# The graph kernel's two program blocks joined into one, with waits on data and seven early loads

## The chip, the cores and the metric

The kernel runs on one core of one Trainium2 chip. Times are device microseconds of that core for one execution. The time of a kernel is the median of its timed runs. The profile is one further execution, taken by the hardware profiler; its times count from the start of its span.

## What is computed

Two graph layers over 50,000 nodes of 128 float32 features and 12,500 edges, sorted by target. Cut to what matters:

```
# layer 0: MLP on node and summed edge features
agg = segment_sum(edge_attr, dst)
h   = layer_norm(relu([x, agg, u] @ W1 + b1)) ; h = layer_norm(relu(h @ W2 + b2))
x1  = layernorm(x + h @ W3 + b3)
# layer 1: two sage convolutions, each with mean over the incoming edges
def sage(x, Wl, bl, Wr):
    mean = segment_sum(x[src], dst) / max(count, 1)
    out  = mean @ Wl.T + bl + x @ Wr.T ;  return out / max(norm(out), eps)
h   = relu(sage(x1, Wl0, bl0, Wr0)) ; h = relu(sage(h, Wl1, bl1, Wr1))
out = layernorm(x1 + h)
```

## The kernel before

The nodes are cut into 97 groups of 512 rows (128 partitions by 4 rows) and a tail of 336, the edges into 25 groups of 512. A group is one item of work, 256 KB. There are three program blocks. Each has one program per engine (SyncE issues the plain loads and stores, GpSimd the indirect ones), and a block ends at a barrier: no engine goes on to the next block before all engines have finished the one before.

The first block loads weights and prepares lists. It is not changed.

The second block is the first stage (L517 to L927 of the kernel before). It handles 123 items, nodes and edges mixed, the last 48 of them nodes and the tail. Each item passes through a software pipeline of ten places (twelve on SyncE): in "place" i an engine does its step k for item i-k; `run_phase` writes the places out, or puts equal ones in a loop. For each item the stage makes x1 (layer 0) and stores it in the DRAM table x1_table (in the profile x_table; SyncE, L555 to L561, place n+8). For a node item it also makes h1, the node part of the first convolution, and stores it in h1_table (in the profile h_table; L568 and L571, place n+11). The end of an item is long: x1 is turned (TensorE L682), copied (ScalarE L739), multiplied (TensorE L643, into PSUM bank 5 or 6), squared and summed (ScalarE L746), rooted (L700), inverted (VectorE L804) and scaled into one of the two h1 buffers (ScalarE L723). L723 waits until the store of the item two before, from the same buffer, has landed (semaphore h1_out). SyncE ends its program with waits until every x1 and h1 store has landed. The order of work of each engine is written by hand: its program runs strictly in order, and each DMA is a place in it.

The third block holds the merged later stages (L966 to L1240), 148 items in the order of `later`: four nodes, then node and "edge1" in turn 25 times, the rest of the nodes and the tail, then 25 "edge2" items. A node item loads `rows` from h1_table (SyncE L987, three buffers, a new one when TensorE has turned the item three before) and, one place later, `xg` from x1_table (L1000, six buffers); rows is turned (TensorE L1031), copied (ScalarE L1094), multiplied (L1067), squared and summed (ScalarE L1102), the residual xg is added by TensorE (L1077), and the row is normalised and stored in the output (SyncE L1014, for the tail L1011, place n+9). An edge1 item gets its rows from x1_table (SyncE L977) and its 512 messages from it by four indirect loads (GpSimd L1202, five and four places ahead, three buffers), sums them over runs of equal target (VectorE L1179) and stores a corrected h1 row. GpSimd then gathers messages for edge2 from h1_table (L1225) after all edge1 stores, and, after all node stores into the output have landed, scatters the edge2 results over them (L1238, 100 instructions).

The few lines that the change turns on, from the end of SyncE's first stage:

```
                run_phase(sp, S, DEPTH1 + 2, body)
                sp.wait_ge(counts_moved, 16 * 4)
                for s in range(3):
                    last = max(n for n in range(L1) if n % 3 == s)
                    sp.wait_ge(x1_out[s], stored1(last, 3))
```

Of the kernel before, what the change touches and what calls it, by code (L numbers as in the profile page):

```python
# [20 lines left out]
ALU = mybir.AluOpType  # L21
ACT = mybir.ActivationFunctionType
# [90 lines left out]
def build(nc, A, out):  # L113
# [19 lines left out]
    with ExitStack() as ctx:  # L133
# [378 lines left out]
        with nc.Block() as block:  # L512
            @block.sync
            def _(sp):
                def body(at):
                    n = at.i
                    if S.kind(n) is not None:  # L517
                        if S.kind(n) == "edge":
                            e = (n % 6) // 3
                            k = at.value(lambda i: S.upto(i, "edge") - 1)  # L520

                            at.wait(sp, compared, lambda i: S.upto(i, "edge") - 2)
                            size = E - (EG - 1) * G if n == 3 * EG - 1 else G
                            first = at.value(lambda i: (S.upto(i, "edge") - 1) * G)
                            sp.dma_start(src_row[:, e, 0:size], row_of(A["src"], first, size)).then_inc(src_row_in[e], 16)
                            at.wait(sp, ea_turned, lambda i: S.upto(i, "edge") - 2)
                            if n == 3 * EG - 1:
                                for j in range(-(-size // P)):
                                    some = min(P, size - j * P)
                                    sp.dma_start(ea[0:some, e, j, :], A["edge_attr_128"][first + j * P:first + j * P + some]).then_inc(ea_in[e], 16)  # L530
                            else:
                                sp.dma_start(ea[:, e], A["edge_attr_128"][0:(EG - 1) * G].rearrange("(g j p) f -> g p j f", p=P, j=J)[k]
                                             ).then_inc(ea_in[e], 16)
                        else:
                            at.wait(sp, xb_done, lambda i: i - 5)
                            dst = xg[:, n % 6].rearrange("p j f -> p (j f)")
                            if S.kind(n) == "tail":
                                sp.dma_start(dst[0:TAIL], tail_rows(A["x"])).then_inc(x_in[n % 6], 16)
                            else:
                                k = at.value(lambda i: S.upto(i, "node") - 1)  # L540
                                sp.dma_start(dst, node_rows(A["x"], k)).then_inc(x_in[n % 6], 16)
                    if at.i == 9:
                        assert at.reg is None
                        sp.wait_ge(parts_ready, 1)
                        sp.dma_start(inv_line, span_g[0:EG, :]).then_inc(counts_moved, 16)
                        sp.wait_ge(pick_ready, 5)
                        for part in range(3):
                            sp.dma_start(inv3[32 * part:32 * part + EG, :], inv_parts[0:EG, part]).then_inc(counts_moved, 16)
                    n = at.i - 8
                    if S.kind(n) is not None:  # L550
                        at.wait(sp, x1_done, lambda i: i - 7)
                        at.wait(sp, x1_out[n % 3], lambda i: stored1(i - 11, 3))
                        of = x1[:, n % 3].rearrange("p j f -> p (j f)")
                        if S.kind(n) == "tail":
                            sp.dma_start(tail_rows(x1_table), of[0:TAIL]).then_inc(x1_out[n % 3], 16)  # L555
                        elif S.kind(n) == "edge":
                            k = at.value(lambda i: S.upto(i - 8, "edge") - 1)
                            sp.dma_start(edge_rows(x1_table, k), of).then_inc(x1_out[n % 3], 16)
                        else:
                            k = at.value(lambda i: S.upto(i - 8, "node") - 1)  # L560
                            sp.dma_start(node_rows(x1_table, k), of).then_inc(x1_out[n % 3], 16)  # L561
                    n = at.i - 11
                    if S.kind(n) in NODES:
                        at.wait(sp, h1_done, lambda i: S.upto(i - 11, *NODES))
                        at.wait(sp, h1_out[n % 2], lambda i: stored1(i - 13, 2, NODES))
                        of = h1[:, n % 2].rearrange("p j f -> p (j f)")
                        if S.kind(n) == "tail":
                            sp.dma_start(tail_rows(h1_table), of[0:TAIL]).then_inc(h1_out[n % 2], 16)  # L568
                        else:
                            k = at.value(lambda i: S.upto(i - 11, "node") - 1)  # L570
                            sp.dma_start(node_rows(h1_table, k), of).then_inc(h1_out[n % 2], 16)  # L571
                run_phase(sp, S, DEPTH1 + 2, body)
# [8 lines left out]
            @block.tensor  # L581
            def _(pe):
                def nodes(n):
                    return S.upto(n, *NODES)

                def body(at):
                    n = at.i - 3
                    if S.kind(n) is not None:
                        at.wait(pe, r1T_done, lambda i: i - 2)
                        at.wait(pe, z2_done, lambda i: i - 3)  # L590
                        for j in range(J):
                            mm = pe.matmul(bank[2][:, j * F:(j + 1) * F], r1T[:, n % 2, j * F:(j + 1) * F], w2c, start=True, stop=True)  # L592
                        mm.then_inc(y2_ready, 1)
                    n = at.i - 1
                    if S.kind(n) is not None:
                        edge = S.kind(n) == "edge"
                        at.wait(pe, xT_done, lambda i: i)
                        at.wait(pe, r1_done, lambda i: i - 1)
                        if edge:
                            at.wait(pe, agg_done, lambda i: S.upto(i - 1, "edge"))  # L600
                        pe.matmul(bank[1][:, :], ones3[:, :], on_all(bias_rows[:, 1]), start=True, stop=False)
                        for j in range(J):
                            to = bank[1][:, j * F:(j + 1) * F]
                            mm = pe.matmul(to, xT[:, n % 2, j * F:(j + 1) * F], w1x, start=False, stop=j == J - 1 and not edge)  # L604
                            if edge:
                                sums = aggT[:, (n % 6) // 3, j * F:(j + 1) * F]
                                mm = pe.matmul(to, sums, w1e, start=False, stop=j == J - 1)
                        mm.then_inc(y1_ready, 1)
                    if at.i == 1:
                        pe.wait_ge(ends_ready, 1)  # L610
                        pe.transpose(bank[7][:, 0:P], ends, identity[:, :]).then_inc(ends_done, 1)
                    n = at.i - 2
                    if S.kind(n) is not None:
                        at.wait(pe, r1_done, lambda i: i - 1)
                        at.wait(pe, r1T_done, lambda i: i - 2)
                        at.wait(pe, r2T_done, lambda i: i - 4)
                        for j in range(J):
                            mm = pe.transpose(bank[3][:, j * F:(j + 1) * F], r1[:, n % 2, j, :], identity[:, :])
                        mm.then_inc(r1_turned, 1)
                    n = at.i  # L620
                    if S.kind(n) is not None:
                        if S.kind(n) == "edge":
                            at.wait(pe, xd_in[(n % 6) // 3], lambda i: 16 * J * ((S.upto(i, "edge") + 1) // 2))
                        else:
                            at.wait(pe, x_in[n % 6], loaded1)
                        at.wait(pe, x1T_done, lambda i: nodes(i - 8))
# [639 lines left out]
```

## Time and profile before

| | |
|---|---|
| median of 3 runs | 1307.8 us (1307.09 to 1308.7) |
| the profiled execution's own time | 1307.55 us |
| its span | 1305.8 us |
| busy: TensorE matmul, VectorE, ScalarE, GpSimd | 87%, 79%, 79%, 63% of the span |
| first stage | to about 787 us |
| later stages | from 789 us |

The shares are means over stages with different limits. The span is 1.75 us shorter than the execution's own time, and that time lies inside the spread of the runs. A timeline row gives start, duration, engine, line, operation, output and inputs, and in brackets how long the engine had been idle and what ended it. A row of a table by stretches gives the stretch, its length, the busy time of each engine with its instruction count, the granted TensorE clock, the share of the 16 DMA engines in use and GB/s.

### The profile page before, as it was taken

The numbers are of one execution on the slowest core, as the hardware profiler recorded it, in microseconds if no ns is written. First come the engines' busy times: TensorE is split into PE (matmuls) and PEld (weight loads), VectorE is DVE, ScalarE is ACT, GpSimd is POOL, SyncE is SP. The second block draws the span as 40 slices with busy tenths as digits, with TensorE's granted clock in tenths as the row PEclk, the third lists the DMA queues.
The fourth block names the chain that finished last, engine by engine and source line by source line (L and its number), as shares of the span: only waits on it lengthen the run. The fifth ranks groups of instructions, "written<-read, shape, count | busy, mean of one in ns | idle before, by whom it ended". The sixth has DMA issues, their size and how long they took to land. (4 is left out here: it accounts for less than half of the span.)

```text
span 1305.8 us, 36238 instructions
## 1 busy us (share of the span) xinstructions
PE 1138.9 (87%) x9138; PEld 1028.0 (79%) x9163; DVE 1028.1 (79%) x3189; ACT 1030.2 (79%) x4093; POOL 828.8 (63%) x847
## 2 busy tenths in 40 slices
PE   1499999999999999999999977999999899899900
PEld 1399999999999999999999966888866666688700
DVE  3499999999999999888888854888867777799810
ACT  0267887777887778999999985888899999988810
POOL 1457878888888875655666646777437773027775
PEclk9999999999999999999999997999999999999955
DMA  2434444444444433444443337899899999887510
GB/s 65 171 90 142 151 149 149 145 145 144 153 150 147 149 124 129 140 144 140 143 138 138 130 113 227 272 283 271 263 325 322 328 321 313 286 274 239 159 46 29
DMA packets 139122, 236.55 MB, mean 181 GB/s; under 512 B 20138, under 2 KB 34957, under 8 KB 138920
## 3 DMA queue, kind: packets, MB, share of 16 engines
q1 hardware_dynamic: 126248, 210.84, 49.2%
q0 software_dynamic: 12800, 24.85, 6.8%
q8 instruction: 30, 0.49, 0.2%
q14 instruction: 44, 0.36, 0.1%
HBM read 140.39 MB, written 96.54 MB: 181 GB/s over the span
## 5 line engine op out<-in xcount | busy, mean ns | idle before, releaser
L905 POOL TENSOR_TENSOR x<-v,ln_raw 128x512 f32<-128x512 f32 x123 | 128.9, 1048 | 159.1 <-DVE inv L804 156.9
L763 DVE BATCH_NORM_STATS2 ln_raw<-results 128x6 f32<-128x256 f32 x492 | 182.6, 419 | 4.3 <-ACT results L717 4.2
L1067 PE MATMUL bank<-wbuf,x1T 128*128 128x128 f32 x1184 | 182.4, 277 | 1.3 <-issue 1.3
L1067 PEld LDWEIGHTS bank<-wbuf,x1T 128*128 128x128 f32 x1184 | 169.8, 194 | 7.0 <-issue 1.9
L913 POOL TENSOR_TENSOR xb<-xg,bias 128x512 f32<-128x512 f32 x123 | 160.2, 1302 | 6.8 <-PE bank L629 6.8
L1238 POOL DMA_INDIRECT out_dram<-results,out_idx x100 | 98.7, 987 | 102.5 <-DMA out_dram<-x 72.3
L1102 ACT ACTIVATE junk<-bank 128x128 f32<-128x128 f32 x592 | 157.0, 300 | 0.0
L604 PE MATMUL bank<-wbuf,results 128*128 128x128 f32 x984 | 143.7, 277 | 0.0
L811 DVE SCALAR_TENSOR_TENSOR results<-bank,inv,bias 128x128 f32<-128x128 f32 x492 | 138.5, 344 | 5.7
L820 DVE SCALAR_TENSOR_TENSOR v<-bank,inv,xb 128x128 f32<-128x128 f32 x492 | 137.8, 343 | 4.8 <-PE bank L636 2.2
L604 PEld LDWEIGHTS bank<-wbuf,results 128*128 128x128 f32 x984 | 137.5, 194 | 4.6
L908 POOL TENSOR_TENSOR x<-x,inv 128x512 f32<-128x512 f32 x123 | 127.9, 1040 | 18.6 <-POOL x L905 16.1
L1225 POOL DMA_INDIRECT results<-h_table,row_idx x100 | 99.6, 996 | 59.9 <-issue 30.2
L1102 ACT ACTIVATION_READ_ACCUMULATOR junk<-bank 128x1 f32 x592 | 136.9, 234 | 0.0
L1031 PEld LDWEIGHTS bank<-identity,rows 128*128 128x128 f32 x592 | 73.3, 142 | 75.8 <-issue 64.2
L636 PE MATMUL bank<-wbuf,r 128*128 128x128 f32 x984 | 130.8, 276 | 2.2 <-ACT r L734 2.2
L592 PE MATMUL bank<-wbuf,results 128*128 128x128 f32 x984 | 130.3, 276 | 2.1 <-DVE results L811 1.9
L1077 PE MATMUL bank<-xg,identity 128*128 128x512 f32 x246 | 126.0, 595 | 3.2 <-DVE bank L1141 3.2
L1202 POOL DMA_INDIRECT ea<-x_table,idx_now x100 | 100.5, 1005 | 39.6 <-issue 22.2
L883 POOL DMA_INDIRECT xg<-in_x_dram,idx_now x100 | 102.7, 1027 | 35.8 <-POOL idx_now L893 16.7
L636 PEld LDWEIGHTS bank<-wbuf,r 128*128 128x128 f32 x984 | 120.0, 192 | 2.7 <-ACT r L734 2.6
L592 PEld LDWEIGHTS bank<-wbuf,results 128*128 128x128 f32 x984 | 119.6, 192 | 2.8 <-issue 2.3
(186 smaller groups left out, 3143.6 us busy)
## 6 DMA issues: line engine op xcount, KB each, us to landing
x_table<-x SPq DMA_DIRECT2D x122, 256.0 KB, 2.0
h_table<-results SPq DMA_DIRECT2D x122, 256.0 KB
rows<-h_table SPq DMA_DIRECT2D x122, 256.0 KB
xg<-x_table SPq DMA_DIRECT2D x122, 256.0 KB
xg<-in_x_dram SPq DMA_DIRECT2D x97, 256.0 KB, 2.7
out_dram<-x SPq DMA_DIRECT2D x97, 256.0 KB
inv_count<-inv_line SPq DMA_DIRECT2D x27, 256.0 KB, 4.5
rows<-x_table SPq DMA_DIRECT2D x25, 256.0 KB
```

The lines of the kernel that those rows point to most:

```text
L592: mm = pe.matmul(bank[2][:, j * F:(j + 1) * F], r1T[:, n % 2, j * F:(j + 1) * F], w2c, start=True, stop=True)
L604: mm = pe.matmul(to, xT[:, n % 2, j * F:(j + 1) * F], w1x, start=False, stop=j == J - 1 and not edge)
L636: mm = pe.matmul(bank[4][:, j * F:(j + 1) * F], r2[:, n % 2, j * F:(j + 1) * F], w3c, start=True, stop=True)
L763: ins = V.bn_stats(ln_raw[:, at.i % 2, layer, pair, :], row_pair(of, pair))
L811: ins = V.scalar_tensor_tensor(out=z2[:, n % 2, j, :], in0=bank[2][:, j * F:(j + 1) * F], scalar=inv[:, par, j:j + 1], in1=bias2[:, :], op ...
L820: ins = V.scalar_tensor_tensor(out=v3[:, n % 2, j, :], in0=bank[4][:, j * F:(j + 1) * F], scalar=inv[:, par, 4 + j:5 + j], in1=xb[:, n % 3 ...
L905: Q.tensor_tensor(x1[:, n % 3], v3[:, n % 2], on_rows(ln_part(1 - at.i % 2, 1)[:, 2]), ALU.subtract).then_inc(x1_centred, 1)
L908: Q.tensor_tensor(x1[:, n % 3], x1[:, n % 3], on_rows(inv[:, at.i % 2, 8:12]), ALU.mult).then_inc(x1_done, 1)
L913: Q.tensor_tensor(xb[:, n % 3], xg[:, n % 6], bias3[:, :, :], ALU.add).then_inc(xb_done, 1)
L1067: mm = pe.matmul(zb[:, j * F:(j + 1) * F], x1T[:, n % 2, j * F:(j + 1) * F], wr, start=k == EARLY, stop=j == J - 1 and k not in EDGES)
L1077: pe.matmul(bank[2 + n % 6][:, :], identity[:, :], xg[:, n % 6].rearrange("p j f -> p (j f)"), start=False, stop=True, skip_group_check=Tr ...
L1102: nc.scalar.activation(junk[:, j, :], bank[2 + n % 6][:, j * F:(j + 1) * F], ACT.Square, accum_out=ssq[:, n % 2, j:j + 1]).then_inc(ssq_re ...
```

## The change

The second and the third block become one block: each engine's program of the first stage (now a function first_sync, first_tensor, ...) is called at the head of its program of the later stages, and there is no barrier between. What the barrier guaranteed is now waited for where the data or the buffer is used. SyncE's waits for all stores move to place 5 of its later stages. In place 131 of its first stage (the ninth after the last item's number, behind the store of h1 of item 119 and ahead of those of items 120, 121 and 122) SyncE issues seven loads of the later stages: rows of items 0 to 2 from h1_table and, after a wait for the last xb_done, xg of items 0 to 3 from x1_table; the later stages then skip these loads. The other engines get the waits shown. VectorE's list row_idx signals a semaphore of its own in place of a link of a chain. Everything else of both stages is the same but for indentation; the moved bodies are left out here.

```diff
-        with nc.Block() as block:
-            @block.sync
-            def _(sp):
+        def wait_x1_stored(eng):
+            for s in range(3):
+                last = max(n for n in range(L1) if n % 3 == s)
+                eng.wait_ge(x1_out[s], stored1(last, 3))
+        def wait_h1_stored(eng):
+            for s in range(2):
+                last = max(n for n in range(L1) if n % 2 == s)
+                eng.wait_ge(h1_out[s], stored1(last, 2, NODES))
+        AHEAD, AHEAD_X = 3, 4
+        def first_sync(sp):
                 def body(at):
...
+                if at.i == L1 + 8:
+                    assert at.reg is None and set(later.kinds[:AHEAD_X]) == {"node"}
+                    for m in range(AHEAD):
+                        sp.dma_start(rows[:, m].rearrange("p j f -> p (j f)"), node_rows(h1_table, m)).then_inc(rows_in[m], 16)
+                    sp.wait_ge(xb_done, L1)
+                    for m in range(AHEAD_X):
+                        sp.dma_start(xg[:, m].rearrange("p j f -> p (j f)"), node_rows(x1_table, m)).then_inc(res_in[m], 16)
...
                 run_phase(sp, S, DEPTH1 + 2, body)
-                sp.wait_ge(counts_moved, 16 * 4)
-                for s in range(3):
-                    last = max(n for n in range(L1) if n % 3 == s)
-                    sp.wait_ge(x1_out[s], stored1(last, 3))
-                for s in range(2):
-                    last = max(n for n in range(L1) if n % 2 == s)
-                    sp.wait_ge(h1_out[s], stored1(last, 2, NODES))
...
-                        link(V.tensor_copy(row_idx[:, :, :], fsel[:, 1]))
+                    V.tensor_copy(row_idx[:, :, :], fsel[:, 1]).then_inc(listed_rows, 1)
...
             @block.sync
             def _(sp):
+                first_sync(sp)
                 def body(at):
+                    if at.i == AHEAD_X + X1:
+                        sp.wait_ge(counts_moved, 16 * 4)
+                        wait_x1_stored(sp)
+                        wait_h1_stored(sp)
-                    if k is not None:
+                    if k is not None and n >= AHEAD:
...
-                    if k in FULL:
+                    if k in FULL and n >= AHEAD_X:
...
             @block.tensor
             def _(pe):
+                first_tensor(pe)
+                left = {1: (z2_done, L1), 2: (r2T_done, L1), 3: (v3_done, L1), 4: (h1_done, NG + 1), 6: (ranks_out, EG)}
                 def body(at):
                     n = at.i
+                    if n == 0:
+                        pe.wait_ge(x1T_done, NG + 1)
+                    if n in left:
+                        pe.wait_ge(*left[n])
+                    if n == 3:
+                        pe.wait_ge(agg_done, EG)
+                        pe.wait_ge(r1_done, L1)
...
             @block.scalar
             def _(act):
+                first_scalar(act)
+                act.wait_ge(z_ready, NG + 1)
                 def body(at):
+                    if at.i == 6:
+                        wait_x1_stored(act)
+                        act.wait_ge(x1_turned, NG + 1)
...
             @block.vector
             def _(dve):
+                first_vector(dve)
+                for read in (y1_ready, y2_ready, y3_ready):
+                    dve.wait_ge(read, L1)
...
+                    if at.i == 6:
+                        wait_x1_stored(dve)
+                        dve.wait_ge(x1_turned, NG + 1)
...
             @block.gpsimd
             def _(pool):
+                first_gpsimd(pool)
+                pool.wait_ge(listed_rows, 1)
+                pool.wait_ge(ea_turned, EG)
+                wait_x1_stored(pool)
...
                 wait_edges_stored(pool)
+                wait_h1_stored(pool)
+                for read in (r1_turned, z2_turned):
+                    pool.wait_ge(read, L1)
```

## Rows read from the trace of the kernel before

**Rows 1.** The page, TensorE's clock and DMA share in 40 slices of 32.6 us.

```profile
PEclk9999999999999999999999997999999999999955
DMA  2434444444444433444443337899899999887510
```

**Rows 2.** The chain of work that ended last, in time: start, us, what.

```profile
1161.40 3.81 DMA out_dram<-x
...
1166.14 1.02 POOL out_dram L1238
```

**Rows 3.** The page's costliest groups, GpSimd's scatters: busy, mean ns | idle, releaser.

```profile
L1238 POOL DMA_INDIRECT out_dram<-results,out_idx x100 | 98.7, 987 | 102.5 <-DMA out_dram<-x 72.3
```

**Rows 4.** Busy time by stretches of 30 us: edge1 stage, node stage.

```profile
815.00:845.00 30.00, 29.06 (x214) 24.86 (x213) 26.41 (x65) 26.51 (x134) 21.59 (x26) 1.00 0.87 266
...
965.00:995.00 30.00, 27.10 (x159) 18.86 (x159) 21.25 (x76) 29.85 (x150) 22.95 (x24) 1.00 0.96 312
```

**Rows 5.** Timeline, end of the first stage.

```profile
777.66 0.35 SPq L555 DMA_DIRECT2D x_table<-x  x1
...
778.10 0.34 SPq L571 DMA_DIRECT2D h_table<-results  x1
...
780.08 0.33 SPq L571 DMA_DIRECT2D h_table<-results  x1
...
780.60 1.16 PE L643 MATMUL bank<-wbuf,x1T 128*128 128x128 f32 x8 [1.90 <-ACT x1T L739]
...
785.41 1.14 ACT L723 ACTIVATE results<-bank,inv 128x128 f32<-128x128 f32 x4 [0.32 <-DVE inv L804]
786.57 0.35 SPq L568 DMA_DIRECT2D h_table<-results  x1
```

**Rows 6.** Timeline, start of the later stages.

```profile
789.18 0.83 SPq L987 DMA_DIRECT2D rows<-h_table  x2
789.25 0.18 POOL L1211 COPY idx_now<-row_idx 128x4 int32<-128x4 int32 x1 [11.62 <-POOLq L512]
...
792.01 1.12 PE L1031 MATMUL bank<-identity,rows 128*128 128x128 f32 x4 [10.26 <-DMA rows<-h_table]
...
793.17 0.60 ACT L1094 ACTIVATE x1T<-bank 128x512 f32<-128x512 f32 x1 [6.62 <-PE bank L1031]
...
793.91 1.09 PE L1031 MATMUL bank<-identity,rows 128*128 128x128 f32 x4 [0.78 <-ACT x1T L1094]
...
798.01 0.33 SPq L977 DMA_DIRECT2D rows<-x_table  x1
```

**Rows 7.** Busy time by stretches of 1 us around the barrier.

```profile
779.00:780.00 1.00, 0.00 (x0) 0.00 (x0) 0.00 (x0) 1.00 (x5) 0.00 (x0) 1.00 0.84 307
...
781.00:782.00 1.00, 0.75 (x7) 0.56 (x6) 0.17 (x1) 0.89 (x7) 0.00 (x0) 1.00 0.63 238
782.00:783.00 1.00, 0.00 (x0) 0.00 (x0) 0.25 (x1) 0.68 (x4) 0.00 (x0) 0.75 0.00 0
...
793.00:794.00 1.00, 0.22 (x2) 0.12 (x2) 0.00 (x0) 0.60 (x1) 0.69 (x2) 0.50 1.00 373
...
797.00:798.00 1.00, 1.00 (x6) 0.94 (x5) 0.00 (x0) 0.00 (x0) 0.72 (x1) 0.50 0.96 293
...
799.00:800.00 1.00, 1.00 (x9) 1.00 (x8) 0.19 (x1) 0.74 (x7) 0.69 (x2) 0.71 0.84 219
```

**Rows 8.** The same, around an earlier pause of TensorE.

```profile
765.00:766.00 1.00, 1.00 (x6) 1.00 (x7) 0.61 (x2) 1.00 (x7) 1.00 (x1) 0.72 0.29 106
...
768.00:769.00 1.00, 1.00 (x7) 1.00 (x7) 0.97 (x4) 0.64 (x3) 0.92 (x2) 0.57 0.00 0
```

**Rows 9.** DMA issues by line: count, size, median us to landing.

```profile
x_table<-x SPq DMA_DIRECT2D x122, 256.0 KB, 2.0
```

**Rows 10.** Timeline, VectorE where satisfied waits stand between instructions.

```profile
805.59 0.20 DVE L1145 RECIPROCAL inv<-std 128x8 f32<-128x8 f32 x1
805.70 0.38 DVE L1150 BATCH_NORM_STATS2 bn<-bank 128x6 f32<-128x256 f32 x1
```

More of the change, by code:

```diff
@@ new lines, in wait_x1_stored @@
+        def wait_x1_stored(eng):
[7 more added lines that the diff above has]
+        AHEAD, AHEAD_X = 3, 4
+        rows_in = [sem(f"rows_in{s}") for s in range(3)]
+        res_in = [sem(f"res_in{s}") for s in range(6)]
@@ new lines, in first_gpsimd, with on_rows, gather, body @@
+        def first_gpsimd(pool):
+            Q = nc.gpsimd
+            last_row = pool.to_reg(N - 1)
+            def on_rows(per_row):
+                return per_row.rearrange("p (j a) -> p j a", a=1).to_broadcast([P, J, F])
+            def gather(n, part):
+                e = (n % 6) // 3
+                for j in (2 * part, 2 * part + 1):
+                    Q.indirect_dma_start(out=xg[:, n % 6, j, :], out_offset=None, in_=A["x"],
+                                         in_offset=bass.IndirectOffsetOnAxis(ap=idx_now[:, e, j:j + 1], axis=0),
+                                         bounds_check=last_row, oob_is_err=False).then_inc(xd_in[e], 16)
+            def body(at):
+                n = at.i + 2
+                if S.kind(n) == "edge":
+                    at.wait(pool, xb_done, lambda i: i - 3)
+                    k = at.value(lambda i: S.upto(i + 2, "edge") - 1)
+                    Q.tensor_copy(idx_now[:, (n % 6) // 3, :], x_idx[:, k, :]).then_inc(x_idx_now, 1)
+                    at.wait(pool, x_idx_now, lambda i: S.upto(i + 2, "edge"))
+                    gather(n, 0)
+                n = at.i + 1
+                if S.kind(n) == "edge":
+                    gather(n, 1)
+                n = at.i - 6
+                if S.kind(n) is not None:
+                    at.wait(pool, inv_done, rounds)
+                    at.wait(pool, ln3_raw, lambda i: i - 5)
+                    at.wait(pool, x1_turned, lambda i: S.upto(i - 9, *NODES))
+                    at.wait(pool, x1_out[n % 3], lambda i: stored1(i - 9, 3))
+                    Q.tensor_tensor(x1[:, n % 3], v3[:, n % 2], on_rows(ln_part(1 - at.i % 2, 1)[:, 2]),
+                                    ALU.subtract).then_inc(x1_centred, 1)
+                    at.wait(pool, x1_centred, lambda i: i - 5)
+                    Q.tensor_tensor(x1[:, n % 3], x1[:, n % 3], on_rows(inv[:, at.i % 2, 8:12]), ALU.mult).then_inc(x1_done, 1)
+                n = at.i - 3
+                if S.kind(n) is not None:
+                    at.wait(pool, x_turned, lambda i: i - 2)
+                    at.wait(pool, v3_done, lambda i: i - 5)
+                    Q.tensor_tensor(xb[:, n % 3], xg[:, n % 6], bias3[:, :, :], ALU.add).then_inc(xb_done, 1)
+            run_phase(pool, S, DEPTH1, body)
```

705 lines of the change are left out of this document (331 added, 374 removed).

## The prediction

> **What bounds the kernel now.** I read the page's 40 slices first, then the chain of waits, then busy time by stretches, then the timeline around the barrier.
>
> The slices [rows 1] show where the barrier lies: the granted clock is 9 or 10 tenths everywhere but in one slice (7, about 783 to 816 us) and at the end, and the DMA share goes from 4 tenths in the first stage to 8 and 9 in the later ones. So the barrier is one short hole in an otherwise full kernel, and the question is how much of the hole goes, and whether what goes arrives at the end.
>
> The end is read backwards. The last thing is GpSimd's 100 scatters. They begin at 1166.14, when the tail's store into the output, issued at 1161.40, has landed 3.81 us later [rows 2]; GpSimd had idled 72.3 us for it [rows 3]. They take 0.987 us each [rows 3] and follow each other after the 0.30 us of issue; whatever brings that tail store earlier brings the end earlier, one for one. Behind the hole comes the edge1 stage, in which TensorE is busy 29.06 of 30 us, and then the node stage, in which ScalarE is busy 29.85 of 30 and the DMA engines 0.96 [rows 4]. Both are chains of items, each item waiting for the one before on the full engine. But for the clock, below, nothing in them depends on when it starts, so a start that is earlier on every engine and queue makes everything behind it earlier by the least of these shifts.
>
> **The hole.** The first stage's last work is ScalarE's h1 of the tail, item 122, at 785.41 for 1.14 us, to 786.55; SyncE issues its store at 786.57 [rows 5]. Then come in series: the store's landing and the barrier (SyncE's first load is issued at 789.18, 2.61 us after the store), the landing of that load (TensorE starts at 792.01, 2.83 us later), TensorE's turning, and ScalarE's copy at 793.17, before which ScalarE idled 6.62 us [rows 6]. Of the 2.61 us about 2.0 are the landing, by the median of the x1 stores [rows 9], so the barrier as such has some 0.6.
>
> **What goes.** With the change rows of item 0 are loaded from about 778.5, right behind the store issued at 778.10 for 0.34 us [rows 5], and have landed when TensorE ends its last product of the first stage (780.60 for 1.16, to 781.76) [rows 5]. TensorE's first turning in the later stages waits only for the last x1T copy, which that same product waited for, so it happens at about 782, beside ScalarE's last three microseconds. ScalarE's copy can then follow its own last h1 directly. If ScalarE ends at 786.55 as before, its copy starts there and not at 793.17: **6.6 us** less. ScalarE is now the late one; TensorE's second turning waits for its copy as it did before.
>
> GpSimd's gathers for edge1 need the list (made long before), and the x1 stores landed: the last was issued at 777.66 [rows 5], landed by about 779.7, instead of 789.25 [rows 6]. That is 9.5 us earlier, more than ScalarE's shift; it only means that the gathers get ahead until their three buffers are full. I count nothing, with 0 and 1 us as ends.
>
> SyncE's loads of items 3 and 4 stand behind the tail's h1 store in its queue, so they are issued at about 787 to 789, against a use some 6 us later. At place 5 SyncE waits for all stores, then loads the rows of the first edge item, which before were issued at 798.01 [rows 6]; with the h1 tail landed by 792 and a schedule 4 to 6 us earlier than before, this wait is over in time. Cost nothing; if the cover were gone the price would be the microseconds by which that landing passes about 793.
>
> **What is added.** First, the seven loads (each about 0.42 us of SyncE's time, from the 0.83 us of two [rows 6]) are issued ahead of the h1 store of item 120, which before went out at 780.08 [rows 5]. It now goes out at about 781.5, and its bytes come behind 7 x 262,144 = 1.84 MB of loads. This matters: h1 of item 122 goes into the buffer of item 120 and waits until that store has landed. Before, the store's bytes moved in 781 to 782 (238 GB/s in that microsecond) [rows 7], over three microseconds ahead of need. Now: the store of item 119 has the DMA engines to about 780.0 (307 GB/s in 779 to 780) [rows 7]. The loads then move at between 293 and 373 GB/s, the rates of the microseconds 797 and 793 with loads and gathers together [rows 7]: 4.9 to 6.3 us. GpSimd's first four gathers (64 KB each) take 0.7 to 0.9 us of the same engines, the store's own 0.26 MB another 0.7 to 0.9, and I put 0.2 for its completion. It lands at 786.5 to 788.3 and ScalarE's h1 of item 122, due at 785.41, starts **1.1 to 2.9 us late**. I take 2.0. The outer ends are 0 (stores not held back by loads) and 4 (a still slower rate, the 266 GB/s of the edge1 stage, and a late completion) [rows 4].
>
> The Trainium skill speaks to this point, and against the change: "DMA: Bandwidth & Descriptors", section "Two DMAs through the same engine are not ordered", says that within one queue of one DMA engine descriptors start in the order of the queue, though a later one may finish writing first. By it the store does not start before the seven loads have started, and the gain is 4.6 us and not 6.6. No row of the kernel before shows a store behind loads on an idle start; the nearest is the tail's output store, 3.81 us to landing among full DMA engines [rows 2] against the usual 2.0 [rows 9], and it points the same way.
>
> Second, the waits: TensorE gets eight, ScalarE five, VectorE seven, GpSimd nine and SyncE's six are moved. All but the x1 and h1 store waits are satisfied when reached. The trace shows what a satisfied wait costs an engine with work queued: VectorE's reciprocal runs from 805.59 to 805.79 and the next statistic, behind a wait, starts at 805.70 [rows 10], so nothing. The upper end is GpSimd's 0.30 us between two indirect DMAs, and only TensorE's three of the first places lie where it might be late: 0 to 0.9 us, and I take 0.
>
> **TensorE's clock.** In the hole TensorE idled 10.26 us [rows 6]; its granted clock fell during 782 to 783 (mean 0.75) to 0.50, that is 1.2 GHz, and came back to 2.4 GHz during 799 (mean 0.71) [rows 7]. So TensorE ran its first 7.3 us at half speed, nearly without a gap from 793.91 on [rows 6], which puts TensorE on the path of the first places. With the change it still pauses from about 782.5 to 788.5, so I expect the fall again; but an earlier pause shows a return after about 3.3 us (fall in 765, mean 0.72; return in 768, mean 0.57) [rows 8]. Between 3.3 and 7.3 us at half speed, and half of each slow microsecond given back where TensorE is the late engine: 0 to 2.0 us gained, and 1 us lost if it returns later than before. I take +0.8.
>
> **The sum.** 6.6 - 2.0 + 0 + 0 + 0.8 = **5.4 us**. Against the profiled execution's 1307.55 us (span 1305.8 and 1.75 around it) this is 1302.15; the median of the runs is 0.25 above that execution, so 1302.4 us.
>
> **The rivals.**
> The store is not held back (chance 0.13). The whole 6.6 us arrives, with the clock's 0.8 to 2.0: 7.4 to 8.6 us, 1299.2 to 1300.4. For it: loads and stores are different directions, and reads and writes of DRAM could overlap; against it: one queue carries both.
>
> The shift is filled up again in the full stages (chance 0.13). In the node stage ScalarE and the DMA engines are full together [rows 4]; were the edge1 stage set by something that the change does not move, for instance the landing of gathers in three buffers, 2.6 to 5.1 of the 5.4 us would be lost again and the time would be 1305.0 to 1307.5. Against it: GpSimd starts even earlier than ScalarE. The same would come if the store's delay were 5 to 6.6 us.
>
> Slower (chance 0.06): the held-back store alone decides. ScalarE's last h1 stands behind the drain of seven loads and the store, 2.1 MB with the store, and gathers beside them. If the reads of h1_table and x1_table and the writes into the same memory ran at half of the 293 GB/s of [rows 7], it would be 14 to 15 us from 780.0, the h1 would start near 795, 9.5 us late, and all the 6.6 would be gone with 3 more: 1310.7. It decides from a landing later than 792.0; beyond 794.6 the loss can be measured. Against it: 293 to 373 GB/s with loads and gathers mixed [rows 7].
>
> Not doing what it says, with another wait as strict as the barrier (part of the second rival): SyncE's wait at place 5 is the candidate, and it lies behind two loads.
>
> **How the numbers follow.** Forecast 0.68 (3.0 to 7.0 us gained, 1300.8 to 1304.8), unhindered 0.13, filled up 0.13, slower 0.06. The range reaches down to 1299.9, into the unhindered case, and up to 1305.4, into the filled-up one. A difference of 0.2% (2.6 us) is about the least that a measurement of this kernel tells from none. Faster by more: 0.68 + 0.13 and a little of the third case, less a little of the first, 0.82; within 0.2%: 0.13; slower: 0.05.
>
> **What would show it.** TensorE's first L1031 at about 782, then a pause until 788; ScalarE's first L1094 directly behind the last L723, at 787 to 789.5; that L723 with a wait for the DMA of the h1 buffer of 1 to 3 us (none: the first rival); the first gather near 780; granted clock half for 3 to 7 us after the restart; the stretch from ScalarE's first L1094 to the tail's output store as long as before (368.2 us, 793.17 to 1161.40) less the clock's term. The prediction is wrong if that stretch grew by 2 us or more, or if L723 starts after 789.5.

## The result, and the profile after

The changed kernel takes 1301.17 us (median of 5 runs, 1300.10 to 1301.83) against 1307.09 for the kernel before in the same comparison (1305.51 to 1308.70): ratio 0.9949, with the 95% interval 0.9935 to 0.9964. It is faster by 5.9 us by the two medians; the ratio is not the quotient of the two medians, and by it the gain is 6.7 us, with 4.7 to 8.5 as its interval. A second comparison, labelled control below, gave 0.9957 (0.9941 to 0.9974), 5.6 us. The forecast was 1302.4, the range 1299.9 to 1305.4. The profiled execution has a span of 1299.9 us against 1305.8.

The timeline of the changed kernel where the barrier was: start, duration, engine, line, operation, output and input, and in brackets the idle time before and what ended it.

```profile
777.08 0.35 SPq L576 DMA_DIRECT2D x_table<-x  x1
...
777.91 1.44 SPq L566 DMA_DIRECT2D rows<-h_table  x3
...
779.39 2.28 SPq L569 DMA_DIRECT2D xg<-x_table  x4
779.49 0.19 POOL L1253 COPY idx_now<-row_idx 128x4 int32<-128x4 int32 x1 [2.44 <-DMA x_table<-x]
...
781.77 1.57 SPq L592 DMA_DIRECT2D h_table<-results  x2
...
782.69 0.63 PE L1057 MATMUL bank<-identity,rows 128*128 128x128 f32 x4 [1.51 <-DMA rows<-h_table]
...
788.86 1.14 ACT L735 ACTIVATE results<-bank,inv 128x128 f32<-128x128 f32 x4 [4.33 <-DMA h_table<-results]
...
789.87 0.61 ACT L1126 ACTIVATE x1T<-bank 128x512 f32<-128x512 f32 x1
...
790.63 1.09 PE L1057 MATMUL bank<-identity,rows 128*128 128x128 f32 x4 [7.31 <-ACT x1T L1126]
```

SyncE issues the three loads of rows and the four of xg from 777.91 to 781.67, and only then the h1 store of item 120. TensorE turns the first rows at 782.69, having waited 1.51 us for them; that is over a microsecond later than forecast and costs nothing, since ScalarE is the late one. ScalarE's last h1 (L735) starts at 788.86 where it started at 785.41 before [rows 5]: it had been idle 4.33 us, for the h1 store's DMA. Its first copy of the later stages (L1126) follows at 789.87, before at 793.17 [rows 6]. GpSimd copies the index list for its first gather at 779.49 instead of 789.25.

Busy time of the changed kernel by stretches of 1 us; the columns are those of [rows 7]:

```profile
779.00:780.00 1.00, 0.00 (x0) 0.00 (x0) 0.00 (x0) 1.00 (x5) 0.19 (x1) 1.00 1.05 191
780.00:781.00 1.00, 0.98 (x8) 0.97 (x8) 0.00 (x0) 1.00 (x9) 0.80 (x1) 1.00 0.90 197
781.00:782.00 1.00, 0.18 (x2) 0.00 (x0) 0.42 (x2) 0.57 (x3) 0.70 (x2) 1.00 0.93 268
...
786.00:787.00 1.00, 0.00 (x0) 0.00 (x0) 0.00 (x0) 0.00 (x0) 0.70 (x2) 0.89 1.05 408
...
793.00:794.00 1.00, 1.00 (x8) 1.00 (x8) 0.00 (x0) 0.00 (x0) 0.69 (x2) 0.69 0.90 227
```

The DMA engines are full (0.90 to 1.05) from 779 on, where before they were idle in between, but move only 191 to 268 GB/s from 779 to 782. The granted clock falls at the end of 786 to half (1.2 GHz), TensorE having done nothing since 783.3, and is back at 2.4 GHz at 793.6, 3.0 us after TensorE's restart at 790.63. In the kernel before it came back at 799.6, 7.6 us after the restart at 792.01; the prediction had read 7.3 from [rows 7].

At the end, the scatters of the changed kernel:

```profile
1160.61 1.03 POOL L1283 DMA_INDIRECT out_dram<-results,out_idx  x1 [72.08 <-DMA out_dram<-x]
```

The first stage, nearly the same in all kernels, is by itself 0.6 us shorter in this profile: its last x1 store is issued at 777.08 against 777.66, and over all profiles of this study it lies between 775.55 and 777.66. So from here on I count from that store. The first copy then comes at 12.79 us instead of 15.51, 2.7 us earlier, and the first scatter at 383.53 instead of 388.48 us, 4.95 earlier. **2.7 us came over the barrier and 2.2 more came later**, on the way through stages that the change left alone; in the second profile of this kernel, control below, it is 2.4 and 2.5. The stretch that the prediction named as its test, from ScalarE's first copy of the later stages to the issue of the tail's output store, was 368.2 us and is now 366.3 (789.87 to 1156.15). The other 1.0 of the 5.9 us of the span are the first stage's 0.6 and 0.4 in the scatters and the end.

### The profile page after: what moved, and what is told of

The parts are those of the page before. It is cut to its first block and busy times, and to the rows that moved or that the text cites. A ratio compares the mean times of both kernels' runs of the same rounds, so it can differ in the third digit from the quotient of the medians.

```text
span 1299.9 us, 36262 instructions
## 1 busy us (share of the span) xinstructions
PE 1141.7 (88%) x9163; PEld 1028.4 (79%) x9163; DVE 1029.0 (79%) x3189; ACT 1030.9 (79%) x4093; POOL 829.9 (64%) x847
```

## The experiments

All times are medians; ratios are of the kernel against the kernel before on the same chip, with 95% intervals. The kernels were measured in four comparisons, each with the kernel before beside them: the changed kernel by itself; control, store_first, merged_only and barrier_loads; rows_only, gpsimd_late, kept_busy and gathers_written_out; and the last three rows. From one comparison to another the ratios are safer to compare than the medians; 0.001 is 1.3 us. The last four columns are from one profile each. The first three of them count in us from the last x1 store, the fourth is TensorE's total wait for gathered messages from 800 to 945 us.

| kernel | us | ratio | first gather list copied | first copy | first scatter | wait for gathers |
|---|---|---|---|---|---|---|
| before | 1307.09 to 1308.85 | 1 | 11.59 | 15.51 | 388.48 | 3.1 |
| changed | 1301.17 | 0.9949 (0.9935 to 0.9964) | 2.41 | 12.79 | 383.53 | 1.9 |
| control (changed, again) | 1301.98 | 0.9957 (0.9941 to 0.9974) | 2.40 | 13.10 | 383.54 | 1.6 |
| store_first | 1298.53 | 0.9923 (0.9911 to 0.9936) | 2.41 | 8.77 | 379.68 | 1.6 |
| merged_only | 1304.75 | 0.9975 (0.9965 to 0.9985) | 2.41 | 15.81 | 386.12 | 1.2 |
| barrier_loads | 1311.16 | 1.0019 (1.0008 to 1.0030) | 14.26 | 15.35 | 391.54 | 7.3 |
| rows_only | 1301.52 | 0.9947 (0.9930 to 0.9964) | 2.41 | 9.06 | 381.25 | 1.8 |
| gpsimd_late | 1308.97 | 1.0001 (0.9989 to 1.0013) | 11.76 | 11.51 | 389.32 | 9.2 |
| kept_busy | 1300.94 | 0.9942 (0.9925 to 0.9958) | 2.40 | 8.84 | 379.54 | 2.2 |
| gathers_written_out | 1296.50 | 0.9903 (0.9887 to 0.9920) | 2.41 | 8.78 | 379.62 | 0 |
| before_written_out | 1304.41 | 0.9969 (0.9957 to 0.9981) | 11.63 | 15.33 | 385.55 | 0 |
| late_written_out | 1300.53 | 0.9945 (0.9931 to 0.9958) | 11.54 | 11.28 | 381.51 | 1.3 |
| spread_written_out | 1296.24 | 0.9909 (0.9896 to 0.9921) | 2.41 | 8.79 | 377.84 | 0 |

My theory after the first look: the 4 us are the seven loads queued ahead of a store; the rest of the hole is gone as forecast. The rival: a slow store among full DMA engines, or an end that ScalarE does not set.

**Control.** No edit.

> The changed kernel again, beside the kernel before on the same chip, as the base for the three runs that follow. Both theories: 5.5 to 6.5 us faster than before; ScalarE's last L735 (h1 of item 122) waits about 4 us for the DMA of the h1 buffer, and its first L1126 stands at 789.3 to 790.4.

Both came: 1301.98 us (5.6 us faster by the ratio, 6.9 by the medians), a wait of 4.65 us, the copy at 790.06. Counted from the last x1 store, the two profiles of this kernel have the first copy 0.3 us and the first scatter 0.01 us apart. That is one pair, and it flatters: the six runs of control lie between 1300.60 and 1307.52 us, and two kernels below whose medians are 0.3 us apart have their first scatters 1.8 us apart. A difference of 1 us or so between two scatters is not shown by one profile each.

**The store first.**

```diff
-                if at.i == L1 + 8:
-                    for m in range(AHEAD):
...
                 n = at.i - 8
...
                         sp.dma_start(node_rows(h1_table, k), of).then_inc(h1_out[n % 2], 16)
+                if at.i == L1 + 8:
+                    for m in range(AHEAD):
...
```

> The seven loads are issued behind the h1 store of item 120 instead of ahead of it, in the same place. Theory (the 4 us wait of ScalarE's last L735 is the seven loads queued ahead of that store): the wait goes to under 0.5 us, the first copy of the later stages stands at about 786 instead of 789.9, and the time is 3 to 4 us below the changed kernel's. Rival (loads and gathers fill the DMA engines and the store is slow wherever it is issued; or the end is set by something else than ScalarE): wait of 2 us or more, or the same time as the changed kernel within 1 us.

Timeline of this kernel, ScalarE's last h1 and first copy:

```profile
785.05 1.14 ACT L735 ACTIVATE results<-bank,inv 128x128 f32<-128x128 f32 x4 [0.32 <-DVE inv L815]
...
786.07 0.61 ACT L1126 ACTIVATE x1T<-bank 128x512 f32<-128x512 f32 x1
```

The wait is gone: the last h1 starts 0.32 us after VectorE's result, as before the change [rows 5], and the copy follows at 8.77 us from the last x1 store. That is the whole 6.7 us that the forecast had as its first term. The time falls by 3.4 us against the control. So the store is not slow wherever it is issued: its place behind the seven loads made the wait. (Ahead of them it is also issued some 2 us sooner.) This is where the rule of the Trainium skill that the prediction cited is seen at work ("DMA: Bandwidth & Descriptors", section "Two DMAs through the same engine are not ordered"): within one queue of one DMA engine descriptors start in queue order. The trace is in line with it, with 4.33 us of idle time for the store's landing where the store was issued behind seven loads and none where it was issued ahead of them.

**Merging alone.**

```diff
-        AHEAD, AHEAD_X = 3, 4
+        AHEAD, AHEAD_X = 0, 0
...
-                if at.i == L1 + 8:
-                    for m in range(AHEAD):
...
-                    if at.i == AHEAD_X + X1:
+                    if at.i == 5:
```

> One block, waits on data, but none of the seven early loads; SyncE's waits for all stores stay at place 5. Theory (merging by itself takes away the tail store's landing and the barrier, 2.6 us, but rows of item 0 are then loaded behind the tail's h1 store): L735 does not wait, TensorE's first turning at about 789 and ScalarE's first copy at about 790.2, so 2.5 to 3.5 us faster than before in that copy, and in all within 1 us of the changed kernel: the loads bring 3 to 4 us and cost 4. Rival (the early loads are what the gain comes from, merging is worth nothing): no faster than before by more than 1 us.

Timeline of this kernel, TensorE's first turning and ScalarE's first copy:

```profile
790.18 1.09 PE L1050 MATMUL bank<-identity,rows 128*128 128x128 f32 x4 [10.53 <-DMA rows<-h_table]
...
791.36 0.60 ACT L1119 ACTIVATE x1T<-bank 128x512 f32<-128x512 f32 x1 [6.91 <-PE bank L1050]
```

A miss for both. The copy did not come 2.5 to 3.5 us earlier; at 15.81 us it is 0.3 us later than before. The rows were asked for at 784.87, 2.2 us sooner after the last x1 store than before, but took till 790.18. GpSimd's gathers were already on the DMA engines, and the tail's h1 store stood right ahead in the queue; which of the two held the rows up was not tried. And yet the kernel is 3.3 us faster by its ratio (0.9975), and the first scatter is 2.4 us earlier. With ScalarE not one bit earlier, the place left for this gain is GpSimd, which starts 9.2 us earlier, and TensorE's waits for gathers do fall from 3.1 to 1.2 us. The prediction had counted that start at nothing. Up to here it is an argument; the runs from GpSimd held back on test it.

**The barrier with the loads.** The kernel before, with the seven loads at the place where the change has them.

```diff
+                    if at.i == L1 + 8:
+                        for m in range(AHEAD):
...
                     n = at.i - 8
...
-                    if k is not None:
+                    if k is not None and n >= AHEAD:
```

> The barrier kept, with the seven loads ahead of the h1 store of item 120 as in the change. Theory: ScalarE's last L723-like instruction waits 4 us as in the changed kernel, to about 790.5, then store landing and barrier 2.6 us, TensorE's first turning at about 793.2 and ScalarE's copy at about 794.4, that is 1 to 1.5 us later than before: 0.5 to 2 us slower than before. Rival (the wait of 4 us comes from GpSimd's early gathers, which the barrier keeps back here): no wait, end of ScalarE at 786.5, copy at about 790.5, 2 to 3 us faster than before.

Timeline of ScalarE in this kernel:

```profile
787.50 1.14 ACT L734 ACTIVATE results<-bank,inv 128x128 f32<-128x128 f32 x4 [2.96 <-DMA h_table<-results]
792.44 0.60 ACT L1103 ACTIVATE x1T<-bank 128x512 f32<-128x512 f32 x1 [3.79 <-PE bank L1040]
```

The sign and size are as the theory had them, 1.0019 (1.0008 to 1.0030), 2.3 us slower, but not for its reason. The wait was 3.0 us and not 4, and the copy at 15.35 us is as early as before. What is later is GpSimd, behind the barrier: 14.26 us instead of 11.59. Its 2.7 us turn up at the scatters as 3.1.

**The new theory** needed figures on GpSimd. From the timelines I took, for each of the 25 edge1 items, the time of GpSimd's copy of the index list and of TensorE's turning of the gathered messages. Their difference is GpSimd's lead; here it is in us for items 1, 5, 9, 13, 17, 21 and 25:

```
before               12.5  14.3  13.2  11.3  10.2   9.2   9.3
changed              18.2  17.4  15.2  13.3  11.4  10.2  10.3
barrier_loads         8.7  10.4   9.7   9.2   9.1   9.0   9.8
gpsimd_late           8.5   9.6   9.5   9.1   8.9   8.7  10.1
before_written_out   11.7  13.5  13.8  14.1  14.4  15.1  15.8
gathers_written_out  15.1  16.7  15.7  15.8  15.8  15.8  15.8
```

In the kernel before the lead grows up to item 5 and then shrinks to the end of the stage. GpSimd needs 5.9 us for an item in the loop and TensorE some 5.6 (the lead of the kernel before falls by 5.1 us over 16 items), so GpSimd is the slower of the two; TensorE looks like the bound only as long as the lead lasts. At a lead of about 9 us TensorE waits for gathers. That is so at the end of the stage before, and from its start where GpSimd starts late. Of the 25 groups of gathers the first six are written out already and come every 5.4 us (the second after 5.7); the other 19 stand in a loop and come every 5.9. The loop costs GpSimd half a microsecond each time, between the copied list and the first gather, where the program has only a wait. GpSimd's timeline in the kernel before (loop) and in gathers_written_out:

```profile
863.79 0.19 POOL L1211 COPY idx_now<-row_idx 128x4 int32 x1
864.79 1.01 POOL L1202 DMA_INDIRECT ea<-x_table,idx_now  x1 [0.81 <-POOL idx_now L1211]
```

```profile
861.22 0.19 POOL L1253 COPY idx_now<-row_idx 128x4 int32<-128x4 int32 x1
861.68 1.02 POOL L1244 DMA_INDIRECT ea<-x_table,idx_now  x1 [0.27 <-POOL idx_now L1253]
```

The idle time is 0.81 us in the loop and 0.27 written out.

**GpSimd held back.** The changed kernel with

```diff
                 pool.wait_ge(listed_rows, 1)
+                pool.wait_ge(h1_done, NG + 1)
```

> The changed kernel with one more wait: GpSimd starts its gathers for edge1 only when ScalarE has done the last h1 of the first stage (at about 790 instead of 779.5). Theory (GpSimd's gathers of the edge1 stage come every 5.9 us, TensorE's items every 5.65 us, so the stage's second half waits for GpSimd unless it has a lead of more than about 9 us between a gather and its use): the lead falls to about 8 us as in the kernel with barrier and early loads, TensorE waits for gathered messages from the middle of the stage on, and the time is 3 to 5 us above the changed kernel's, though the early gathers no longer compete with the store: ScalarE's wait is shorter by 0.5 to 1 us. Rival (TensorE bounds the stage, GpSimd's start is worth nothing, as the prediction had it): the same within 1 us, or faster by the shorter wait.

TensorE's waits from 815 to 945 us, in the kernel before, the changed one and this one: in total, times, longest.

```profile
PE bank L1046 <- DMA ea<-x_table,idx_now: 3.1, 7, 0.7
```

```profile
PE bank L1072 <- DMA ea<-x_table,idx_now: 1.9, 4, 0.8
```

```profile
PE bank L1072 <- DMA ea<-x_table,idx_now: 9.2, 11, 2.2
```

One wait takes all of the gain: 1308.97 us, ratio 1.0001. That is 7.0 us above the control by the medians of two comparisons, and 5.8 by their ratios and by the first scatters, though ScalarE's first copy is 1.3 to 1.6 us earlier than in the changed kernel. The direction is the theory's, the size above its 3 to 5. ScalarE's wait for the h1 store is 3.07 us here against 4.33, and 2.96 in barrier_loads: the part of the 4 us that the early gathers cost is 1.3 us (1.6 against control), the loads alone make 2.7.

**The gathers written out**, on the kernel with the store first.

```diff
-                run_phase(pool, Schedule(S2.kinds[:last_early - 4]), 1, body)
+                run_phase(pool, Schedule(S2.kinds[:last_early - 4]), 1, body, written_out=(EARLY,))
```

> The kernel with the store first, with GpSimd's gathers of the edge1 stage written out instead of in a loop. Theory (the loop adds 0.5 us to each group: 5.4 us between groups while written out, 5.9 in the loop, against TensorE's 5.65): GpSimd's period falls to about 5.4 us or to TensorE's, its lead does not shrink below 12 us, TensorE never waits for a gather, and the edge1 stage is 0.5 to 1.5 us shorter. Rival (the DMA engines or the buffers set the 5.9 us): period and time unchanged within 0.4 us.

The period is 5.4 to 5.5 us, the lead stays at 15.8, TensorE waits for no gather. The time is 2.0 us below store_first in another comparison, with ratios 0.9903 and 0.9923 whose intervals overlap; in the two profiles the first scatters stand within 0.06 us. With an early start the lead is nearly enough, and what the loop then costs is at the edge of what can be told.

**The same edit on the kernel before.**

> The kernel before, barrier and all, with GpSimd's gathers of the edge1 stage written out instead of in a loop. Theory (in the kernel before, too, GpSimd's 5.9 us per group ate its lead from 14 to 9 us, and TensorE waited for gathers at the stage's end): the lead stays at 13 us or more, those waits go, and the time is 1 to 2.5 us below the kernel before. Rival (the gain of the written-out gathers comes only with their early start): within 0.6 us of the kernel before.

1304.41 us, 0.9969 (0.9957 to 0.9981): 3.8 us faster, more than the theory's 1 to 2.5, the first scatter 2.9 us earlier with the first copy where it was (15.33). So in the kernel before, GpSimd's period was worth two thirds of what the whole change brought.

**The same edit on the held-back kernel.**

> The changed kernel with GpSimd held back until ScalarE's last h1, and its gathers written out. Theory (what the held-back start cost, 7 us, was a lead that a period of 5.9 against 5.65 us never gives back): with a period of 5.4 us the lead grows from 8 us to 11 or more and most of the loss is gone, the time is 3 to 6 us below the held-back kernel with the loop. Rival (the loss is the late start itself, passed on to the whole stage): at most 1.5 us below it.

1300.53 us, 8.4 us below gpsimd_late by the medians of two comparisons, 7.3 by their ratios, the first scatter 7.8 us earlier. GpSimd's period is 5.4 us and its lead grows from 8.4 to 12.3 us. What the late start cost was the lost lead, and a faster period gives it back: the rival (the late start passed on whole) is out. The size was underrated again.

**TensorE kept busy in the pause**, on the kernel with the store first.

```diff
+                if at.i >= L1 + 4:
+                    for _ in range(5):
+                        pe.matmul(bank[7][:, :], ones3[:, :], on_all(bias_rows[:, 1]), start=True, stop=True)
...
+                    if n == 1:
+                        for _ in range(11):
+                            pe.matmul(bank[7][:, :], ones3[:, :], on_all(bias_rows[:, 1]), start=True, stop=True)
```

> The kernel with the store first, with added matmuls of constants into a PSUM bank that is not in use: 5 in each of TensorE's last five places of the first stage, 11 behind its first turning of the later stages; their result is read by nothing. They lie in TensorE's pauses. Theory (the low clock after the pause is worth about half of its 4 us): the granted clock stays at 2.4 GHz from 777 to 792, the third and fourth copies of ScalarE come about 1.2 us earlier, and the time is 0.8 to 2 us below the kernel with the store first. Rival (the first places wait for ScalarE and the loads, TensorE's clock is worth nothing there): within 0.4 us of it.

The same stretch of 2 us in the kernel with the store first, and in this one:

```profile
788.00:790.00 2.00, 2.00 (x10) 1.91 (x10) 0.00 (x0) 0.55 (x1) 1.39 (x3) 0.50 1.05 378
```

```profile
788.00:790.00 2.00, 2.00 (x18) 1.87 (x17) 0.00 (x0) 1.05 (x6) 1.39 (x3) 1.00 1.04 381
```

The clock stayed at 2.4 GHz (1.00) where it was at half (0.50) in the kernel with the store first, and ScalarE's third copy came 1.83 us earlier counted from the last x1 store, the fourth 1.05. At the first scatter only 0.14 us of it is left, and the median is no lower (1300.94 against 1298.53, in another comparison; the intervals of the ratios overlap). The theory's 0.8 to 2 us did not come. That the gain is taken up where TensorE waits for GpSimd is an argument from the new theory (it waits 2.2 us for gathers here and 1.6 there); that the medians differ by more than the rival's 0.4 us, upwards, is left open.

**Only the rows ahead.**

```diff
-        AHEAD, AHEAD_X = 3, 4
+        AHEAD, AHEAD_X = 3, 0
```

> Of the seven early loads only the three of rows are issued, still ahead of the h1 store of item 120; xg is loaded in its old places, SyncE's waits for all stores stay at place 5. Theory (ScalarE's wait is the number of bytes queued ahead of that store, about 0.8 us for each load): three loads let the store land at about 782.5 to 783.5, before ScalarE needs the buffer at 784.9, so no wait, first copy at about 786, and a time within 1 us of the kernel with the store first, 3 us below the changed kernel. Rival (it is not the bytes but the store's place behind any load, or the gathers): a wait of 2 us or more remains.

ScalarE's last h1 in this kernel:

```profile
784.82 1.14 ACT L734 ACTIVATE results<-bank,inv 128x128 f32<-128x128 f32 x4 [0.60 <-DMA h_table<-results]
```

With three loads ahead of it the store lands just at need: 0.60 us idle instead of 0.32, and the copy is at 9.06 us. So the number of loads ahead of the store counts, as the theory said, though the store landed 1.3 us later than the theory's latest, at 784.8. The time did not follow: 1301.52 us, as the changed kernel, not as store_first (in another comparison, and the intervals of the ratios just overlap), and the first scatter is 1.6 us later than there. Against store_first two things differ: the rows are loaded ahead of the store, and the four xg loads stand between the first items' other loads. Whether the difference is real, and by what path it comes, was not tried.

**All together**: written-out gathers, and the seven loads behind the stores of three earlier places.

```diff
+                if at.i == L1 + 5:
+                    for m in range(AHEAD):
...
+                if at.i in (L1 + 6, L1 + 7):
+                    sp.wait_ge(xb_done, L1)
+                    for m in ((0, 1) if at.i == L1 + 6 else (2, 3)):
...
```

> A version meant to beat both kernels: gathers written out, and the seven loads issued behind the stores of three places of the first stage, from 9 us earlier (rows in place 128, xg of two items in each of 129 and 130), while the DMA engines are lightly used. Theory (ScalarE's wait is the queue ahead of the h1 stores): no wait of ScalarE for an h1 store, first copy at about 786, a time as that of the kernel with the store first and gathers written out, within 1 us. Rival (loads next to the last x1 stores hold up the first stage's own chain, its last TensorE product or GpSimd's start): ScalarE's last h1 or the first gather over 1 us later, and a time over 1 us above it.

1296.24 us, 0.9909 (0.9896 to 0.9921): the same as gathers_written_out (1296.50, 0.9903) within what can be told, 11.9 us below the kernel before and about 5 below the change. ScalarE's last h1 stands 0.32 us behind VectorE's result and the copy at 8.79 us. These two are the fastest of the study.

## Why the prediction was right, and where it was wrong

**The hole: right in mechanism.** The store's landing, the barrier and the rows' landing went as forecast; the kernel with the store first shows the full term, 6.7 us against 6.6.

**The added queue: right in mechanism, too small. This is the term of the sum that was mis-sized.** The forecast had the last h1 late by 1.1 to 2.9 us and took 2.0; it was late by 4.0 (4.33 of idle time less 0.32), its outermost end. I took 293 to 373 GB/s from [rows 7], microseconds in the middle of a full stretch. From 779 to 782 it was 191, 197 and 268 GB/s (234, 221 and 277 in the held-back kernel, which had no gathers then), and over all nine microseconds from 779 to 788 the mean was 301, near the slow end of my rates and not below it. So a slow rate is not the whole of it: I had also too few bytes. I counted four gathers, and six were issued by 787.0; by the held-back kernel 1.3 us of the 4 are the gathers, for which I had 0.7 to 0.9. The h1 store of item 121, issued right behind that of item 120, I had not counted, and whether it held up the one ahead of it is not shown. How the rest divides was not tried. The sum over the barrier was therefore 2.7 us, not 4.6.

**The clock: right that the low stretch after the restart would be shorter (3.0 us against 7.6), not shown to reach the end.** In the first places it may have helped: the shift of 2.7 us in the first copy had grown by 0.7 by ScalarE's seventh square root of the later stages (817.64 to 813.61, less the first stage's 0.6). But kept_busy turned 1.83 us of such a gain into 0.14 at the scatters. As far as that one profile shows, the 0.8 was a term of the start and not of the end.

**GpSimd's earlier start: wrong.** "I count nothing" is the step that failed in its mechanism. It rested on reading the edge1 stage as TensorE's, from 29.06 busy of 30 us in its first stretch [rows 4]. GpSimd's busy time there, 21.59, hid that it was hardly ever free: of its 8.4 us of idle time 4.3 are the issue between indirect loads and 3.5 stand between the copied list and the first gather. The last third of the stage, where 2.4 of TensorE's 3.1 us of waits for gathers lie, I had not used for this. Measured: with the start held back the gain is gone whole (ratio 1.0001), though the first copy is 4.0 us earlier than in the kernel before (11.51 against 15.51); merged_only gains 3.3 us with its first copy no earlier.

**The least of the shifts: wrong as a measure of the gain.** The prediction made everything behind the start earlier by the least of the shifts. The least was ScalarE's, 2.7 us, and 4.95 came out at the scatters; in merged_only ScalarE's was -0.3, and 2.4 came out. The least shift is only what is sure to come. Where TensorE waits for GpSimd at the stage's end, GpSimd's own earlier start brings more: TensorE's waits for gathers fell by 1.2 us in the changed kernel and by 1.9 in merged_only. For the changed kernel 2.7, these 1.2 and the 0.7 by which the shift grew in the first places add up to 4.6 of the 4.95; for merged_only -0.3 and 1.9 make 1.6 of 2.4. The rest is not accounted for.

**The rivals.** The unhindered case did not come, and store_first shows what it is worth: with the loads in the other order its time is 1298.5, 0.7 below the 1299.2 to 1300.4 forecast for it, part of it again from GpSimd's start. "The shift is filled up again" did not come, but its candidate, gathers and their landing, was the right one; what I held against it, that GpSimd starts even earlier, is what saved the gain. The slower case asked for a landing beyond 792; it was 788.8.

So that the forecast came out 1.2 us from the measured time is in part luck. Two misses of opposite sign met: 2.0 us too little for the queue, and 2.2 us that came through later stages, of which I had only the clock's 0.8.

## What to carry to other kernels

Before a load is moved ahead of a store in the same queue, ask who waits for that store's buffer: the store's data is not late for a reader of its own, but its buffer is late for the next writer, here by 4 us, and putting the store first cost nothing here. Two engines that take turns are compared by their period per item and not by their busy share: the one with the longer period bounds the stage once its lead is used up, and the profile shows it as a lead that shrinks from item to item long before anyone waits. A barrier also takes away leads, and an earlier start of an engine that looks idle can be worth as much as the whole gain: here the gain was gone when GpSimd alone was held back.

## What the runs showed of the hardware that was not expected

Between the copied index list and the first gather, with only a wait in the program there, GpSimd stood 0.81 us in a loop, where the wait's value comes from a register, and 0.27 us written out: 0.5 us for each of the 19 groups in the loop, and 3.8 us of the kernel's time on a stage that looked bound by TensorE. Which part of the loop costs it, the register or something else, was not tried. While seven loads of 256 KB were issued within 3.8 us onto nearly idle DMA engines, these moved 191 to 268 GB/s in three of the first microseconds (779 to 782) at a share of 0.90 and more, well under the 408 GB/s that the same stretch reached in 786. And the first stage, which is nearly the same in every kernel here, ended at times 2.1 us apart in thirteen profiles, so that a difference of 2 us between two spans says little until a common point is subtracted.
